# A perceiver layer on one core: the second group of x rows is normed, turned and multiplied early, between the parts of the value product, and VectorE's bias and mean sums stand between later scalings

### What is the reference?

```
x = x + xattn(layernorm(x), ctx)   # one head: q = ln(x)Wq+bq, k = ln(ctx)Wk+bk, v = ln(ctx)Wv+bv,
                                   # softmax(q k^T / sqrt(512)) v Wo + bo
x = x + attn(layernorm(x))         # 16 heads of 32, 64 x 64 scores, relative position scores, Wo
x = x + ffn(layernorm(x))          # 512 -> 2048 -> 512, weights rounded to -1, 0, 1, exact gelu
```

### What was edited?

The load of x rows of pair 1 goes ahead of all keys. VectorE takes their statistics after the first pair of key tiles, GpSimd norms them after the first x's offsets. TensorE turns them behind the scores of pair 0 and makes the folded product between value parts 0 and 1; ScalarE copies accordingly. In step 0 the old places of these are empty. The turned x (`yTx`) gets memory of its own. VectorE's bias sums move from ahead of the first scaling to behind the second, its mean sums to behind the third. In the second step ScalarE copies the third x before it issues the skewed loads. The load of the self attention's output weights (`awo`) gets a semaphore of its own and moves to the end of step 0's loads.

```diff
--- before.py
+++ after.py
@@ -112,6 +112,7 @@
         yn, at = carve(at, [P, D])
         zn = yn
         wrow, at = carve(at, [P, D])
+        yTx, at = carve(at, [P, KD, P])
         yT, at = carve(at, [P, KD, P])
         q2T, at = carve(at, [P, KD, P])
         k2T, at = carve(at, [P, KD, P])
@@ -121,7 +122,6 @@
         ssb, at = carve(at, [P, H, L])
         psb = ssb
         a_sb, _ = carve(GS_AT, [P, KC, P])
-        yTx, _ = carve(GS_AT + 6144, [P, KD, P])
         b1row, _ = carve(GS_AT, [P, D])
         junk, _ = carve(GS_AT + 2048, [P, D])
         xvo_bias, _ = carve(GS_AT + 4096, [P, D])
@@ -208,7 +208,7 @@
         skew = nc.dram_tensor("skew", (P, H * REL), F32, kind="Internal").ap()
 
         names = ("consts_ready ident_ready padding_set rows_loaded b1_loaded vec_loaded wvo_loaded bias_loaded "
-                 "rel_loaded dense_loaded abv_loaded kt_tail_loaded kt_first_loaded skew_stored skew_loaded stored").split()
+                 "rel_loaded dense_loaded awo_loaded abv_loaded kt_tail_loaded kt_first_loaded skew_stored skew_loaded stored").split()
         names += ("k_dot k_scaled k_ready t_ready sv_ready ksc_ready g2d_ready wqk_ps wqk_ready const_ps const_taken wrow_ps "
                   "wrow_ready xvo_ps xvo_taken center_ps centered vbias_ps vbias_taken x_biased mean_ready").split()
         names += "xs_stats xs_moments xs_var xs_rstd xs_normed x_turned yTx_out a_ps a_ready cq_terms cq_sum cq_done".split()
@@ -317,6 +317,7 @@
                     sp.dma_start(vec, A["vec"]).then_inc(s["vec_loaded"], 16)
                 sp.dma_start(wqT[:, e, :], A["wqT"][:, e, :]).then_inc(wq_loaded[e], 16)
             load_x(0)
+            load_x(1)
             sp.dma_start(b1row, A["b1row"].partition_broadcast(P)).then_inc(s["b1_loaded"], 16)
             load_kt(0, 0)
             load_nat(0, 0)
@@ -330,7 +331,6 @@
             sp.dma_start(wo, A["wo"]).then_inc(s["wvo_loaded"], 16)
             for k in range(4, NG + 1):
                 load_nat(0, k)
-            load_x(1)
             sp.wait_ge(s["wqk_ps"], KD)
             sp.wait_ge(s["const_ps"], 1)
             sp.dma_start(awq, A["aw"][0]).then_inc(s["dense_loaded"], 16)
@@ -353,7 +353,7 @@
                         load_wm(wms[(1, 3, NG).index(k) + 2])
                 if n == 0:
                     sp.wait_ge(s["vbias_ps"], 1)
-                    for i in range(1, 4):
+                    for i in range(1, 3):
                         sp.dma_start(aw[i], A["aw"][i]).then_inc(s["dense_loaded"], 16)
                 if n + 2 < NT:
                     load_x(n + 2)
@@ -370,6 +370,8 @@
                         load_kt(n + 2, 1)
                 for i in following[0:2]:
                     load_wm(i)
+                if n == 0:
+                    sp.dma_start(awo, A["aw"][3]).then_inc(s["awo_loaded"], 16)
 
             for n in range(NT):
                 step(n)
@@ -454,19 +456,21 @@
 
             x_norm(0)
             key_offsets(0)
+            x_norm(1)
             rstd(0, 0)
             rstd(0, 1)
+            key_offsets(1)
 
             def step(n):
                 p, t, r = stages(n)
                 more = p + 1 < NT
-                if more:
+                if n == 0:
+                    pool.wait_ge(s["bias_loaded"], 16)
+                    pool.wait_ge(s["vbias_taken"], 1)
+                    pool.tensor_tensor(xbias, xbias, xvo_bias, ALU.add).then_inc(s["mean_ready"], 1)
+                    x_bias(0)
+                elif more:
                     x_norm(p + 1)
-                    if n == 0:
-                        pool.wait_ge(s["bias_loaded"], 16)
-                        pool.wait_ge(s["vbias_taken"], 1)
-                        pool.tensor_tensor(xbias, xbias, xvo_bias, ALU.add).then_inc(s["mean_ready"], 1)
-                        x_bias(0)
                 if not more:
                     for f in range(4):
                         neg(f)
@@ -479,8 +483,8 @@
                         add_fb2(r)
                 if more:
                     rstd(p + 1, 0)
-                    key_offsets(p + 1)
                     if n:
+                        key_offsets(p + 1)
                         rstd(p + 1, 1)
                 else:
                     neg(4)
@@ -524,6 +528,8 @@
                 act.wait_ge(s["a_ps"], t + 1)
                 if t == 0:
                     act.wait_ge(s["const_taken"], 2)
+                else:
+                    act.wait_ge(s["chunk_scored"], 4 * t)
                 for m in range(KC):
                     act.activation(a_sb[:, m, :], W[2][:, m * P:(m + 1) * P], ACT.Identity, bias=sm(UC + m), scale=1.0).then_inc(s["a_ready"], 1)
 
@@ -647,10 +653,12 @@
             key_offset_sums(0)
             for ch in ORDER[1:]:
                 scores_out(0, ch)
+            yTx_out(1)
             spread_factors(0, 0)
             spread_factors(0, 1)
-            for m in range(KC - 1):
-                value_out(m)
+            value_out(0)
+            a_out(1)
+            value_out(1)
             spread_factors(0, 2)
             spread_factors(0, 3)
 
@@ -663,6 +671,7 @@
                 exps(p)
                 if n == 0:
                     value_out(KC - 1)
+                    key_offset_sums(1)
                     act.wait_ge(s["vbias_ps"], 1)
                     act.copy(xvo_bias, W[0][:, :]).then_inc(s["vbias_taken"], 1)
                 if r is not None:
@@ -678,15 +687,18 @@
                     probs_out(r)
                     ctx_out(r)
                 cT_out(p)
+                if n == 1:
+                    yTx_out(p + 1)
                 if t is not None:
                     skew_load(t)
-                if more:
+                if more and n > 1:
                     yTx_out(p + 1)
                 for i in wms[2:3]:
                     magnitude(i)
-                if more:
+                if more and n:
                     a_out(p + 1)
                     key_offset_sums(p + 1)
+                if more:
                     scores_out(p + 1, 0)
                 for i in wms[3:4]:
                     magnitude(i)
@@ -766,11 +778,13 @@
             def x_turn(t):
 
                 pe.wait_ge(s["xs_normed"], t + 1)
-                if t:
+                if t == 0:
+                    pe.wait_ge(s["ident_ready"], 1)
+                elif t == 1:
+                    pe.wait_ge(s["a_ready"], KC)
+                else:
                     pe.wait_ge(s["pt_taken"], 4 * (t - 1) + 3)
                     at_least(pe, s["probs_taken"], 2 * (t - 2))
-                else:
-                    pe.wait_ge(s["ident_ready"], 1)
                 for c in range(KD):
                     ins = pe.transpose(W[2][:, c * P:(c + 1) * P], y[:, c * P:(c + 1) * P], ident_f)
                 ins.then_inc(s["x_turned"], 1)
@@ -802,7 +816,7 @@
                             pe.wait_ge(s["wrow_ready"], 1)
                     if g == 2:
                         at_least(pe, s["yT_taken"], p)
-                        pe.wait_ge(s["a_ready"], KC * (p + 1))
+                        pe.wait_ge(s["a_ready"], KC * max(p + 1, 2))
                     if g == 3:
                         pe.wait_ge(s["scores_taken"], 4 * p + 4)
                     for i in range(n):
@@ -841,7 +855,7 @@
 
                 pe.wait_ge(s["yT_taken"], t + 1)
                 if t == 0:
-                    pe.wait_ge(s["dense_loaded"], 16 * 4)
+                    pe.wait_ge(s["dense_loaded"], 16 * 3)
                 pe.wait_ge(s["cT_taken"], t + 1)
                 for m in range(KD):
                     for c in range(KD):
@@ -945,6 +959,8 @@
             def att_o(r):
 
                 pe.wait_ge(s["values_taken"], 2 * (r + 1))
+                if r == 0:
+                    pe.wait_ge(s["awo_loaded"], 16)
                 dst = W[0] if r < LAST_T else W[1]
                 for c in range(KD):
                     ins = pe.matmul(dst[:, :], ctxT[:, c, :], awo[:, c, :], start=(c == 0), stop=(c == KD - 1))
@@ -1034,6 +1050,7 @@
             ins.then_inc(s["wrow_ps"], 1)
             for ch in ORDER:
                 scores(0, ch)
+            x_turn(1)
 
             def value_product(ms):
 
@@ -1062,10 +1079,12 @@
                 if t is not None:
                     q_rows(t)
                 if n == 0:
-                    value_product(range(KC - 1))
+                    value_product((0,))
+                    a_rows(1)
+                    value_product((1,))
                 key_factors(p)
                 if n == 0:
-                    value_product(range(KC - 1, KC))
+                    value_product((2,))
                 if t is not None:
                     k_rows(t)
                 turn_probs(p, 0)
@@ -1286,8 +1305,9 @@
                                          op1=ALU.add).then_inc(s["t_ready"], 1)
             dve.tensor_scalar(sm(KSC, KD), col("attn_bk", 0, KD), DH ** -0.5, None, ALU.mult).then_inc(s["ksc_ready"], 1)
```

(16 more changed lines are left out.)

### What did one profiled run look like?

How to read it: one execution, slowest core, us unless ns; L and a number is a source line. 1 busy time by engine, 2 the same in 40 slices (tenths; PEclk the granted TensorE clock), 3 DMA queues, 4 the chain that set the end, 5 groups by cost and what they waited for, 6 DMA issues and landing times.

```text
span 556.0 us, 10383 instructions
## 1 busy us (share of the span) xinstructions
PE 517.0 (93%) x4137; PEld 295.8 (53%) x4137; DVE 349.0 (63%) x777; ACT 196.4 (35%) x455; POOL 193.7 (35%) x132
## 2 busy tenths in 40 slices
PE   4987789987999999999999999999988879999997
PEld 2634245653764855666485575666574334444443
DVE  5747484384768459377665845957596895435333
ACT  0333014424623541653373355145143552211110
POOL 0221234224306244440821524359364992000000
PEclk9997899999999999999999999999999999999999
DMA  8999599499499779859959986953527420002002
GB/s 294 418 381 418 194 361 374 148 367 302 178 386 254 282 285 269 325 208 367 264 208 382 256 309 242 230 195 146 115 77 190 152 75 1 0 1 77 0 2 75
DMA packets 42096, 122.45 MB, mean 220 GB/s; under 512 B 19640, under 2 KB 21432, under 8 KB 37312
## 3 DMA queue, kind: packets, MB, share of 16 engines
q1 hardware_dynamic: 24256, 109.20, 54.3%
q10 hardware_dynamic: 17792, 12.58, 9.6%
HBM read 111.29 MB, written 10.49 MB: 219 GB/s over the span
## 4 chain that ended last, share of the span: by engine, by line
PE 58%; DVE 14%; DMA 8%; issue 7%; POOL 5%; ACT 4%; SPq 3%; ACTq 0%; DVEq 0%; POOLq 0%
PE u_ps L927 12%; PE s_ps L1158 9%; PE w_ps L1143 8%; DMA area<-in_nat_dram 6%; PE u_ps L848 5%; PE s_ps L837 5%; PE w_ps L950 4%; DVE area L1253 3%; POOL area L418 2%; PE w_ps L859 2%; PE w_ps L941 2%; DMA area<-in_kt_dram 2%; PE w_ps L913 1%; DVE area L1343 1%; DVE area L1301 1%
## 5 line engine op out<-in xcount | busy, mean ns | idle before, releaser
L1253 DVE BATCH_NORM_STATS2 area<-area 128x6 f32<-128x384 f32 (+1 forms) x208 | 99.8, 546 | 30.1 <-DMA area<-in_nat_dram 30.1
L927 PE MATMUL u_ps<-area 128*64 128x384 f32 (+1 forms) x416 | 74.1, 500 | 5.0 <-DVE area L1319 5.0
L837 PE MATMUL s_ps<-area 128*64 128x512 f32 (+1 forms) x384 | 69.2, 503 | 2.4 <-DMA area<-in_kt_dram 1.3
L1158 PE MATMUL s_ps<-area 128*128 128x512 f16 x256 | 60.2, 378 | 4.8 <-DVE area L1557 4.8
L453 POOL TENSOR_SCALAR area<-area 128x512 f16<-128x512 f32 x32 | 55.8, 1760 | 15.3 <-DMA area<-in_wf_dram 15.3
L1143 PE MATMUL w_ps<-area 128*128 128x512 f16 x256 | 60.7, 378 | 0.2 <-ACT area L734 0.2
L418 POOL TENSOR_TENSOR area<-area 128x16 f32<-128x16 f32 (+1 forms) x16 | 39.1, 2441 | 48.0 <-DVE area L1268 48.0
L734 ACT ACTIVATE area<-w_ps,area 128x512 f32<-128x512 f32 x32 | 22.0, 688 | 79.4 <-PE w_ps L1143 74.0
L927 PEld LDWEIGHTS u_ps<-area 128*64 128x64 f32 (+1 forms) x416 | 27.9, 137 | 39.2 <-issue 30.8
L1301 DVE CUSTOM_DVE_ANT_0 area<-w_ps,area 128x512 f32<-128x512 f32 x24 | 15.4, 690 | 52.6 <-PE w_ps L810 52.6
L837 PEld LDWEIGHTS s_ps<-area 128*64 128x64 f32 x384 | 23.2, 136 | 40.0 <-issue 35.4
(11 more groups left out here) (177 smaller groups left out, 832.4 us busy)
## 6 DMA issues: line engine op xcount, KB each, us to landing
area<-in_kt_dram SPq DMA_DIRECT2D x24, 1536.0 KB, 8.4
area<-in_nat_dram SPq DMA_DIRECT2D x48, 768.0 KB, 9.6
area<-in_wf_dram SPq DMA_DIRECT2D x32, 256.0 KB, 8.8
skew<-area ACTq DMA_DIRECT2D x8, 1024.0 KB, 8.8
area<-in_wf_dram SPq DMA_DIRECT2D x16, 512.0 KB, 3.4
area<-in_aw_dram SPq DMA_DIRECT2D x4, 1024.0 KB, 12.9
area<-skew ACTq DMA_DIRECT2D x16, 256.0 KB, 12.9
area<-in_x_dram SPq DMA_DIRECT2D x8, 256.0 KB, 11.3
```

The costliest lines, as they stand in the source:

```text
L837: ins = pe.matmul(S[ch][u * L:(u + 1) * L, 0:n], a_sb[:, c, u * L:(u + 1) * L], x[:, u, c, :], start=(c == 0), stop=(c == KC - 1))
L927: ins = pe.matmul(U[u * L:(u + 1) * L, 0:DC], pT[g % 2][0:m, i, u * L:(u + 1) * L], nat[0:m, j, u, :], start=(j == 0), stop=(j == NJ - 1))
L1158: ins = pe.matmul(S[q], g[i % 3][:, q * P:(q + 1) * P], wf16[:, f, 1, :], start=(f == 0 and z == 0), stop=(f == KF - 1 and z == 1))
L1253: dve.bn_stats(st[b][0:m, 2 * j + u, :], nat[0:m, j, u, :]).then_inc(s["key_stats"], 1)
```

### How long did it take before?

| | |
|---|---|
| three timed runs | 558.35, 558.68, 562.51 us; median 558.68 |
| profiled execution | 557.74 us, span 556.0 us |
| mean granted TensorE clock | 0.991 |
| busy in the span | TensorE 93%, VectorE 63%, ScalarE 35%, GpSimd 35% |
| DMA | 122.45 MB, mean 220 GB/s |

### What did the forecast say?

TensorE's program was taken as the bound from 175 to about 375 us. Terms -7.3 + 2.5 = -4.8 took 557.74 to 552.9; with the median 0.9 above the profiled run, 553.4 was put, likeliest 551.5 to 555.5 (0.55).

### Did it help?

Run time went down by 1.0%.

| | before | changed |
|---|---|---|
| eight timed runs each, median | 560.1 us (558.35 to 562.51) | 555.59 us (555.15 without one run of 607.67; the others 552.54 to 557.25) |
| profiled execution, span | 557.74, 556.0 | 552.54, 550.8 |
| mean granted clock | 0.991 | 0.988 |

The run of 607.67 us had a mean clock of 0.848 and is left out of the ratio. The ratio is 0.9899, 95% interval 0.987 to 0.9928: 1.0% faster, and the interval lies clear of 1. The forecast was 553.4 against 558.68, a ratio of 0.9905. The two profiled executions differ by 5.2 us; both lie at the fast end, the changed kernel's as the fastest of its eight runs and that of before 2.4 us under the median of eight.

A forecast was written before the change was run, and what follows sets the result against it.

The forecast's parts named there:

- The bound: From 175 to about 375 us TensorE's program is the bound; delay from the beginning is carried to the end.
- The early load: Second x's load ahead of keys delays everything behind it in the queue: +0.7 us, bounds 0 and 0.8.
- Norm, transposing and folded product: Second x's early work fits idle time in the first 35 us and ahead of line 810's transposes; cost 0.
- The first two falls go: Half-clock stretches near 47 and 61 us vanish, saving 2.7 us on value product and 1.7 on weighted products.
- The sums beside later work: VectorE's bias and mean sums run beside pair 0's weighted products and bias product, asked for only later; cost 0.
- The 5.2 us are waited away: TensorE's 5.2 us removed ahead of line 837 are lost: it waits 6.2 us for VectorE's norm instead of 1.00.
- The third fall: Clock falls again after the 6.2 us wait for VectorE's norm: 1.7 to 3.4 us lost, 2.5 taken.
- Step two at 0: ScalarE's earlier third-x copy could bring 1 us, but later waits grow and clock could fall; -1.0 to +1.7, 0 taken.
- more given back: Third fall costs 3.4, VectorE waits up to 2 us for keys, or clock falls around 130 us: 555.5 to 557.5; chance 0.18.
- Slower: VectorE's norm at 88.27 doesn't move because pair 1's keys land no earlier: 560 to 561; chance 0.05.
- Nothing gained: Early falls remain because the folded product comes late into its gap: 557.5 to 559.5; chance 0.07.
- no third fall: Clock holds after the long wait for the norm: -7.3 us, 550.4 to 551.3; chance 0.15, shared with more step-two gain.

The follow-up runs named there:

- the sums alone: Kernel before, with only VectorE's bias sums moved behind the second scaling and its mean sums behind the third; 555.37 us, ratio 0.9901.
- all but the sums: Changed kernel, with VectorE's bias and mean sums again ahead of the first scaling; 562.89 us, ratio 1.0051.
- repeat: The changed kernel timed and profiled once more, without edits; 555.24 us, ratio 0.9891, profiled execution 555.49.
- copy behind the loads: Changed kernel, with ScalarE in the second step again issuing the skewed loads before copying the third x; 555.04 us, ratio 0.9908.
- the last version: Changed kernel with pair 1's last score chunk and pair 0's norm moved earlier, and pair 1's queries' product ahead of pair 2's last score chunk; 548.41 us, ratio 0.9775.
- the run with six matmuls: Changed kernel, with six matmuls of no use in the wait ahead of transposing pair 0's normed rows; 554.52 us, ratio 0.9888.
- the chunk in the wait: Changed kernel, with the last chunk of pair 1's scores ahead of transposing the normed rows in the first step; 553.27 us, ratio 0.9874.
- twelve matmuls: Changed kernel, with twelve matmuls of no use in the wait ahead of transposing pair 0's normed rows; 559.89 us, ratio 0.9989.
- the early load: Kernel before, with only the load of the second x moved ahead of all keys; 562.24 us, ratio 1.0004.
- chunk and norm: Changed kernel, first step: pair 1's last score chunk ahead of the transposing, VectorE's sum and norm of pair 0 behind the fourth statistics; 551.27 us, ratio 0.9832.
- the sums and the norm without the early part: Kernel before, with VectorE's sums behind later scalings and pair 0's norm behind the fourth statistics, second x in its old place; 553.64 us, ratio 0.9863.

### Why was the prediction right, point by point?

**The bound.** Right: pair 2's weighted products start at 148.29 in the trace of before and at 143.26 in that of the changed kernel, 5.0 us earlier, and the spans differ by 5.2; what the start gave was carried to the end. The reason given, that no later row has idle time, is too strong: both kernels wait for VectorE around 440 us, but VectorE's work there had moved by the same 5 us.

**The early load,** +0.7: right. The traces show 0.6 at VectorE's last statistics and 0.9 at the first value part, in the mean.

**Norm, transposing and folded product** at no cost in their places: right. The last factors' transposes start at 48.20, forecast 48.35, and 0.32 us of wait are left.

**The first two falls go,** 2.7 and 1.7 us: right; the clock is 1.00 from 45 to 65. **The sums beside later work** at no cost: right, the weighted products started at 53.64, forecast 54.3, and TensorE never waited for a sum. The block from centring on moved by 7.95, forecast 7.3.

**The 5.2 us are waited away:** right, 6.11 us of wait for 6.2 forecast, and shown by experiments: the sums alone are as fast, and the chunk and the earlier norm bring back what the wait had taken.

**The third fall,** 2.5 us: right that it comes, and the size is not a constant. Four executions with this wait of 6.1 us lost 1.5 (all but the sums), 1.6 (changed), 2.2 (repeat) and 3.0 us (copy behind the loads). The first profile of the changed kernel is near the cheap end. There TensorE stood 6.3 us ahead at 85.29, where I had 4.8.

**Step two at 0** was the term that was too small. Its ends were -1.0 and +1.7. The waits grew as described, to 2.24 and 1.31 us, and the clock fell: 4.49 for 2.80, so +1.3 net, from 6.3 to 5.0. I had both mechanisms and took the middle. "If the clock fell elsewhere" stands among the signs of being wrong, and so it did, at 128.14 and at 438.74; the first cost 1.7 us, the second nothing. The idle times around that transposing, the two added, are 2.70, 2.92 and 3.03 us in the three traces in which the clock held there, and from 3.09 to 4.01 in nine in which it fell. In the last version it fell with 2.08 and 0.68, in the run with six matmuls it had fallen before the second idle time began, and at 438.74 with 2.12 alone. So the sum of the idle times goes with the fall in this place and doesn't decide it.

**How good the agreement is.** In the first profile the block gave 0.65 us more than forecast and the third fall cost 0.9 less, while step two cost 1.3 more. That these cancel to 0.2 us is luck. The repeat is only 3.5 us ahead of before at pair 2's weighted products (144.80), and 2.25 in its profiled time. The medians bear the size out: 4.5 us between those of the result (5.0 without the run of 607.67), 5.8 between those of the repeat and the kernel before beside it, for 4.8 by the sum.

The forecast of 553.4 itself is 0.4 under its own sum: 552.9 and 0.9 are 553.8. The median measured, 555.59, lies 2.2 above it, just outside the likeliest band (551.5 to 555.5) and in "more given back"; without the run of 607.67 it is 555.15, just inside. Most of the 2.2 is the median of before, 1.4 above that of its first three runs.

**The rivals.** "Slower" (the key loads set the norm) is refuted: no wait of VectorE for keys between 65.39 and 80.33, nor in the same block of any other of these traces. "Nothing gained" is refuted by the clock from 45 to 65, "no third fall" by the clock from 76.94 on. "More given back" is the one that partly came true: the fall around 130 is there in both profiles of the changed kernel.

Not tested alone is the move of the load of the self attention's output weights; nothing waits for it in the changed trace. Whether it changes when pair 2's keys land is open.

### What carries over to other kernels?

When work is taken off one engine's program, look at once at the engine it next waits for: here 5.2 us of TensorE's work were removed and the wait for VectorE's norm grew by 5.1, while two blocks of sums moved on VectorE gave the whole gain. An idle time can have a second price behind it, the slow clock: 1.5 to 3.0 us behind the wait of 6.1, and nothing behind the same place when the wait was split into 0.98, 0.68 and 1.95 with work between. Useful work that needs nothing of what is waited for (a chunk, the next product) is the best filling. To judge effects of a microsecond or two take the place in the trace as well as the time, and more than one profile.

### What did the runs show of the hardware?

The single waits of 3.10, 3.11, 3.41, 3.52, 4.08, 5.34, 6.09, 6.11 and 6.69 us shown above each had a fall in them or just behind them; with matmuls of no use in the wait of 6.11 there was none. In the second step, where four transposes split the idle time, the clock held with 0.81 and 2.22 us and with 1.58 and 1.34, and fell with 1.23 and 1.86 and with 2.08 and 0.68. In the feed forward block it fell in one execution and held in another with the same single wait of 2.12 us. The stretches at a half lasted 3.4 to 10.2 us. The longest is in the run with the copy behind the loads, from 76.34 to 86.58 by the windows below, 3.4 us longer than in the changed kernel, though the wait was the same 6.1 us.

```profile
76.00:77.00 1.00, 0.00 (x0) 0.67 1.08 442
86.00:87.00 1.00, 1.00 (x4) 0.71 1.02 400
```

The runs' times go with the clock. In five of the experiments (the sums alone, the chunk in the wait, twelve matmuls, the copy behind the loads, the early load) time and mean granted clock of the single runs have a correlation of -0.90 to -0.98, with 0.5 to 0.6 us for each thousandth of clock. If all work in a stretch at a half took twice as long, it would be 0.56, an estimate from the time of 555 us. For the changed kernel and the other experiments it is -0.35 to -0.87 (the last version's four runs all have 0.996), and in one set of runs of the kernel before it is absent. So falls of the clock are the likeliest source of a good part of the spread; why they come in one execution and not in the next is not shown. Fewer long waits don't by themselves make the times closer: chunk and norm spread by 1.4 us over four runs and the last version by 2.3, but the sums and the norm without the early part by 6.0 over six.
